# A router that works in its logits' PSUM bank, with a new table of step places

### What does this kernel compute?

```python
h = layernorm(x) * (1 + ca) + sa
x = x + ga * mamba(h)          # in_proj, 4-tap conv, silu, selective scan
                               # over 16 states of 512 channels, gate, out_proj
h = layernorm(x) * (1 + cb) + sb
x = x + gb * moe(h)

# moe(h), for each token:
g = sigmoid(h @ gate_w.T)                  # 16 experts
topv, topi = top_k(g, 4)
combine[topi] = topv / sum(topv)           # 0 for the other 12
out = shared(h) + sum_e combine[e] * expert_e(h)
```

### Which lines change?

Three things are changed.

The router's intermediate values move. The exponential is written back into the PSUM bank of the logits, and the sigmoid, the equality mask and the ranks take the next three groups of 64 columns of that bank; three grids stay in SBUF. The bank is released by the router's last instruction and no longer by the exponential. The wait for the previous chunk's router falls away, as its values have a bank of their own.

TensorE's `keep_awake` matmuls, ten ahead of the first `y_t` and eight ahead of the first `h2_t` of each chunk, are taken out.

All constants of the step places are replaced (about 100 lines of tables, of which the first are shown). The order of the steps on every engine, and the bank that each use gets, follow from them.

```diff
-LEAD_P0, LEAD_P, LEAD_M = 16.5692, 7.9826, 18.1414
-TICK, ROUTED, UNITS_END = 1.4598, 16.0092, 63.8809
-SOFT = 45.3931
-Z_AHEAD, Y_SOON, Y_LATE = 0.8485, -5.3218, 0.8267
-SLOT = 70.5981
...
+LEAD_P0, LEAD_P, LEAD_M = 15.0144, 7.9431, 36.0807
+TICK, ROUTED, UNITS_END = 1.4518, 15.9615, 63.7567
+SOFT = 45.5768
+Z_AHEAD, Y_SOON, Y_LATE = 0.1288, 0.8173, 0.4752
+SLOT = 69.4835
+SHIFT = {"a_made": -23.732, "b_load": -3.163, "b_store": 2.67, "c_add": 0.947, "c_scale": 0.664, "carry": 0.647, "constants": 1.787,
...
-         "op": ("op_gate", "x1"), "logit": ("logit_exp",), "expert_in": ("e_tanh", "e_act", "e_mul"), "w_t": ("w_evac",),
+         "op": ("op_gate", "x1"), "logit": ("logit_exp", "router"), "expert_in": ("e_tanh", "e_act", "e_mul"), "w_t": ("w_evac",),
...
-        g_sb = sb("g_sb", [P, NJ, NE])
-        rt = [sb(f"rt{n}", [P, NJ, NE]) for n in range(4)]
+        raised, above, below = (sb(name, [P, NJ, NE]) for name in ("raised", "above", "below"))
...
                     def logit_exp(t):
                         key = ("logit", t)
                         ac.wait_ge(*bank_full(key))
-                        if nM(t):
-                            ac.wait_ge(sem["router_done"], nM(t))
-                        ac.activation(g_sb[:, :, :], bank(key)[:, 0:NJ * NE].rearrange("p (j e) -> p j e", j=NJ), ACT.Exp, scale=-1.0 / LIFT).then_inc(bank_read(key)[0], 1)
...
-                        v.wait_ge(sem["const_made"], 6)
-                        above, equal, rank, g = rt[0], rt[1], rt[2], rt[3]
+                        key = ("logit", t)
+                        exped, g, equal, rank = (bank(key)[:, n * NJ * NE:(n + 1) * NJ * NE] for n in range(4))
+                        grid = [place.rearrange("p (j e) -> p j e", j=NJ) for place in (exped, g, equal, rank)]
                         count, total = rt_small
-                        v.wait_ge(*bank_read(("logit", t)))
-                        done(v.tensor_scalar(g_sb[:, :, :], g_sb[:, :, :], 1.0, None, ALU.add))
-                        done(v.reciprocal(g[:, :, :], g_sb[:, :, :]))
+                        v.wait_ge(sem["logit_exped"], nM(t) + 1)
+                        done(v.tensor_scalar(raised[:, :, :], grid[0], 1.0, None, ALU.add))
+                        done(v.reciprocal(grid[1], raised[:, :, :]))
                         for j in range(NJ):
-                            last = v.max(top[:, j, :], g[:, j, :])
+                            last = v.max(top[:, j, :], grid[1][:, j, :])
                             if j < NJ - 1:
                                 last.then_inc(sem["router_step"], 1)
                                 own[0] += 1
                         done(last)
                         fourth = top[:, :, TOPK - 1:TOPK].broadcast_to([P, NJ, NE])
-                        done(v.tensor_tensor(above[:, :, :], g[:, :, :], fourth, ALU.is_gt))
-                        done(v.tensor_tensor(equal[:, :, :], g[:, :, :], fourth, ALU.is_equal))
+                        done(v.tensor_tensor(above[:, :, :], grid[1], fourth, ALU.is_gt))
+                        done(v.tensor_tensor(grid[2], grid[1], fourth, ALU.is_equal))
                         done(v.reduce_sum(count[:, :], above[:, :, :], axis=AX.X))
-
-                        done(v.tensor_tensor_scan(rank[:, :, :].rearrange("p j e -> p (j e)"), restart[:, :, :].rearrange("p j e -> p (j e)"),
-                                                  equal[:, :, :].rearrange("p j e -> p (j e)"), 0.0, ALU.mult, ALU.add))
-                        done(v.tensor_tensor(rank[:, :, :], rank[:, :, :], count[:, :].unsqueeze(2).broadcast_to([P, NJ, NE]), ALU.add))
-                        done(v.tensor_scalar(rank[:, :, :], rank[:, :, :], TOPK + 0.5, None, ALU.is_lt))
-                        done(v.tensor_tensor(equal[:, :, :], equal[:, :, :], rank[:, :, :], ALU.mult))
-                        done(v.tensor_tensor(above[:, :, :], above[:, :, :], equal[:, :, :], ALU.add))
-                        done(v.tensor_tensor(g[:, :, :], g[:, :, :], above[:, :, :], ALU.mult))
-                        done(v.reduce_sum(total[:, :], g[:, :, :], axis=AX.X))
+                        if nM(t) == 0:
+                            v.wait_ge(sem["const_made"], 6)
+                        done(v.tensor_tensor_scan(rank, restart[:, :, :].rearrange("p j e -> p (j e)"), equal, 0.0, ALU.mult, ALU.add))
+                        done(v.tensor_tensor(grid[3], grid[3], count[:, :].unsqueeze(2).broadcast_to([P, NJ, NE]), ALU.add))
+                        done(v.tensor_scalar(below[:, :, :], grid[3], TOPK + 0.5, None, ALU.is_lt))
+                        done(v.tensor_tensor(grid[2], grid[2], below[:, :, :], ALU.mult))
+                        done(v.tensor_tensor(above[:, :, :], above[:, :, :], grid[2], ALU.add))
+                        done(v.tensor_tensor(grid[1], grid[1], above[:, :, :], ALU.mult))
+                        done(v.reduce_sum(total[:, :], grid[1], axis=AX.X))
                         done(v.reciprocal(total[:, :], total[:, :]))
 
                         if nM(t):
                             v.wait_ge(*bank_full(("w_t", last_mix(t))))
-                        v.scalar_tensor_tensor(weigh[:, :, :], g[:, :, :], 0.5 / LIFT ** 2, total[:, :].unsqueeze(2).broadcast_to([P, NJ, NE]),
-                                               ALU.mult, ALU.mult).then_inc(sem["router_done"], 1)
+                        v.scalar_tensor_tensor(weigh[:, :, :], grid[1], 0.5 / LIFT ** 2, total[:, :].unsqueeze(2).broadcast_to([P, NJ, NE]),
+                                               ALU.mult, ALU.mult).then_inc(bank_read(key)[0], 1)
...
                     def y_t(t, j):
-                        if j == 0:
-                            keep_awake(("y_t", t, 0), 10)
                         pe.wait_ge(sem["y_gated"], NJ * nM(t) + j + 1)
                         pe.wait_ge(*bank_room(("y_t", t, j)))
                         for n in range(NB):
                             last = pe.matmul(bank(key)[:, 0:DM], yT[:, j % 2, b, :], out_sb[:, b, :], start=(b == 0), stop=(b == NB - 1))
                         last.then_inc(bank_full(key)[0], 1)
 
-                    def keep_awake(key, n):
-
-                        pe.wait_ge(*bank_room(key))
-                        for _ in range(n):
-                            pe.matmul(bank(key)[:, 0:2 * P], in_w16[0][:, 0, 0:P], in_w16[0][:, 0, 0:2 * P], start=True, stop=True)
-
                     def h2_t(t, k):
-                        if k == 0:
-                            keep_awake(("h2_t", t, 0), 8)
                         pe.wait_ge(sem["x1_normed"], NJ * (nM(t) + 1))
                         pe.wait_ge(*bank_room(("h2_t", t, k)))
                         for n in range(NJ):
                         last.then_inc(bank_full(key)[0], 1)
 
                     def w_t(t):
-                        pe.wait_ge(sem["router_done"], nM(t) + 1)
+                        pe.wait_ge(*bank_read(("logit", t)))
```

More of the change, by code:

```diff
@@ L162 @@
-PLACE = {"b_load_0": 0.352, "b_load_1": 3.063, "b_load_2": 7.901, "b_load_3": -5.114, "b_load_4": 0.869, "b_load_5": 3.166,
[49 rows of a table removed]
-         "in_low": 0.416, "logit": 0.537, "logit_exp": 0.204, "mod_m_load": -1.192, "mod_p_load": 0.549, "op_0": 0.553, "op_1": 0.135,
-         "op_2": 0.151, "op_3": -5.521, "op_gate_0": -0.207, "op_gate_1": -0.256, "op_gate_2": 0.574, "op_gate_3": -9.207,
-         "out_add_0": -0.142, "out_add_1": -0.151, "out_gate_0": 0.018, "out_gate_1": -0.445, "out_store_0": 1.142, "out_store_1": 2.785,
-         "r_add": -0.421, "r_gate": 0.252, "r_load": 0.166, "r_store": 4.589, "router": -0.089, "rows_0": -0.061, "rows_1": -0.193,
[21 rows of a table removed]
@@ L237 @@
-FIRST = {"b_store": -1.691, "delta": -7.942, "dt_bias": -5.55, "dt_high": 0.322, "dt_low": 0.284, "dtp": -0.316, "du": 15.142,
-         "ein_high": 2.29, "ein_load": 1.427, "ein_low": -2.424, "h_rms": -7.043, "h_scale": -2.667, "h_square": 0.779, "hn_high": -2.392,
-         "hn_low": -2.331, "hn_t": -1.045, "in_high": 9.103, "in_low": -7.464, "r_add": -2.869, "r_gate": -3.859, "r_store": 9.187,
-         "skip": 0.46, "skip_evac": 7.151, "skip_t": 2.867, "soft_exp": 3.454, "soft_ln": 1.178, "tap": 0.991, "u": 2.33, "u_tanh": 0.596,
-         "x_load": -1.459, "x_norm": 0.639, "x_rstd": -0.049, "x_scale": 0.35, "x_shift": 0.09, "x_stat": 2.908, "xd": -5.521,
-         "xd_evac": -1.259, "xd_t": 0.226, "xd_t_evac": -0.902, "xi": -4.74, "xi_center": 1.94, "xi_copy": -0.671}
@@ L243 @@
-LAST = {"e_act": -0.086, "e_mul": 0.001, "e_tanh": 0.024, "e_weigh": 5.36, "expert_in": 0.948, "expert_out": 1.413, "h2_high": 1.147,
-        "h2_low": -2.551, "h2_scale": -1.666, "h2_t": -3.41, "logit": 1.396, "logit_exp": 0.191, "op": -0.871, "op_gate": 0.209,
-        "out_add": 1.16, "out_gate": 0.978, "out_store": -0.147, "r_load": 1.398, "router": 0.022, "w_evac": -1.369, "w_load": 2.655,
-        "w_store": 2.436, "w_t": 0.633, "x1": 0.207, "x1_norm": -3.031, "x1_rstd": -2.619, "x1_stat": 0.228, "y_evac": 0.006,
```

(49 more changed lines are left out.)

### Where does the old version spend its time?

The page is one execution under the profiler, slowest core; times in us unless marked ns, Lnnn a source line. Parts: engine busy times, 40 slices in busy tenths (PEclk is TensorE's granted clock), DMA queues, the critical chain, the costliest instruction groups (busy, mean ns, idle before and its releaser), DMA issues.

```text
span 2874.6 us, 52662 instructions
## 1 busy us (share of the span) xinstructions
PE 2407.7 (84%) x16372; PEld 1915.6 (67%) x16372; DVE 2274.8 (79%) x3495; ACT 2127.2 (74%) x4033; POOL 2400.2 (83%) x2382
## 2 busy tenths in 40 slices
PE   4557989879798897979889798988979888797989
PEld 1335767768576775857667576766857677585868
DVE  5777878788787878778787887878878787887853
ACT  4787877778687777877778787777868777786641
POOL 1887998889888898988989899898979988897942
PEclk7668999999999999999999999999999999999999
DMA  2786767867676785777768676786767777676841
GB/s 74 197 178 141 172 154 170 185 140 171 147 171 160 174 184 132 173 169 161 165 150 189 145 172 158 168 185 136 180 147 170 162 171 180 137 171 154 192 101 60
DMA packets 154565, 456.03 MB, mean 159 GB/s; under 512 B 22280, under 2 KB 24968, under 8 KB 154032
## 3 DMA queue, kind: packets, MB, share of 16 engines
q0 software_dynamic: 73728, 268.47, 49.1%
q1 hardware_dynamic: 80560, 184.20, 20.5%
HBM read 166.29 MB, written 17.87 MB: 64 GB/s over the span
## 4 chain that ended last, share of the span: by engine, by line
POOL 49%; issue 29%; DMA 10%; PE 2%; ACT 2%; DVE 2%; POOLq 1%; DVEq 0%; ACTq 0%; SPq 0%
POOL db_sb L701 26%; DMA y_sb<-c_rows 9%; POOL y_sb L713 9%; POOL act L744 7%; POOL y_sb L722 2%; POOL du_sb L688 2%; DMA w_sb<-w_dram 1%; POOL conv L679 1%; PE bank_ps L1461 1%; DVE states L1186 1%; POOLq L698 1%; PE moe_ps L1479 1%; POOL rstd L729 1%; PE bank_ps L1414 0%; ACT da_ps L945 0%
## 5 line engine op out<-in xcount | busy, mean ns | idle before, releaser
L701 POOL TENSOR_TENSOR db_sb<-du_sb,b_sb 128x512 f32<-128x512 f32 x1024 | 1653.2, 1991 | 103.8 <-DVE states L1186 103.2
L713 POOL DMA_DIRECT2D y_sb<-c_rows x512 | 745.1, 1455 | 159.7 <-DMA y_sb<-c_rows 92.9
L918 ACT ACTIVATE c_rows<-rows_ps,xd_sb 128x512 f32<-128x512 f32 x1024 | 687.0, 684 | 169.3 <-DMA y_sb<-c_rows 100.6
L744 POOL TENSOR_TENSOR act<-act,w_sb 128x256 f32<-128x256 f32 x512 | 689.3, 1515 | 119.6 <-DVE act L1273 97.2
L945 ACT ACTIVATE da_ps<-delta,a_sb 128x512 f32<-128x512 f32 x1024 | 702.9, 690 | 64.4 <-DVE states L1186 60.4
L1387 PE MATMUL rows_ps<-ident,states 128*128 128x128 f32 x4096 | 614.5, 287 | 145.2 <-DVE states L1186 91.4
L1461 PE MATMUL bank_ps<-h2T_high,ein_w_high 128*128 128x256 f16 x2304 | 638.2, 277 | 57.9 <-DVE act L1273 31.1
L1186 DVE TENSOR_TENSOR_SCAN states<-da_ps,carry,db_sb 128x512 f32<-128x512 f32 x512 | 643.9, 1274 | 26.1 <-ACT da_ps L945 18.5
L1479 PE MATMUL moe_ps<-eout_sb,act 128*128 128x256 f32 x2304 | 589.8, 388 | 75.0 <-POOL act L744 52.9
L1387 PEld LDWEIGHTS rows_ps<-ident,states 128*128 128x128 f32 x4096 | 502.1, 148 | 225.2 <-DVE states L1186 97.8
L1186 DVE TENSOR_TENSOR_SCAN states<-da_ps,db_sb 128x512 f32<-128x512 f32 x512 | 612.4, 1213 | 41.1 <-ACT da_ps L945 33.4
(11 more groups left out here) (170 smaller groups left out, 2678.5 us busy)
## 6 DMA issues: line engine op xcount, KB each, us to landing
y_sb<-c_rows POOLq DMA_DIRECT2D x512, 512.0 KB, 6.3
b_sb<-b_dram SPq DMA_DIRECT2D x128, 512.0 KB, 5.5
w_sb<-w_dram SPq DMA_DIRECT2D x256, 256.0 KB, 4.0
th_p<-x_dram SPq DMA_DIRECT2D x16, 512.0 KB, 6.9
r_dram<-conv SPq DMA_DIRECT2D x16, 512.0 KB, 2.9
x<-r_dram SPq DMA_DIRECT2D x16, 512.0 KB, 4.6
out_dram<-x SPq DMA_DIRECT2D x32, 256.0 KB, 4.7
mod_p<-mod_dram SPq DMA_DIRECT2D x7, 384.0 KB, 8.9
```

The source lines that it names most:

```text
L701: pool.tensor_tensor(db_sb[:, n % NDB, :], du_sb[:, slots[t][0][0], b, :], b_sb[:, k % NBPAIR, s % BPAIR, :], ALU.mult).then_inc(sem["scal ...
L713: pool.dma_start(y_sb[:, slots[t][0][0], CPAIR * pair:CPAIR * pair + CPAIR, :], c_rows[:, n % NCR, :, :], accum_op=ALU.add).then_inc(c_add ...
L744: pool.tensor_tensor(place, place, w_sb[:, k % NWROWS, n % WROWS, :], ALU.mult).then_inc(sem["e_weighed"], 1)
L918: ac.activation(c_rows[:, n % NCR, j % CPAIR, :], rows_ps[j % 2][:, :], ACT.Copy, scale=xd_sb[:, slots[t][0][0], j, s:s + 1]).then_inc(sem ...
```

### What were the times without the change?

| quantity | value |
|---|---|
| median of 3 runs | 2876.76 us (2871.17 to 2878.23) |
| the profiled execution's own time | 2876.35 us |
| its span in the trace | 2874.6 us |
| GpSimd (POOL) busy | 2400.2 us, 83% |
| TensorE matmul (PE) busy | 2407.7 us, 84% |
| VectorE (DVE) busy | 2274.8 us, 79% |
| ScalarE (ACT) busy | 2127.2 us, 74% |
| mean granted TensorE clock | 0.943 |
| chain of waits, by engine | POOL 49%, issue 29%, DMA 10%, others 2% or less each |

### What was predicted before the run?

GpSimd was taken to bound the steady slots; a tenth of its 383 us of idle time, 38 us, goes and half of that comes back: 2877 - 19 = 2858 us, range 2815 to 2900 us.

### Did it help?

The edit saved 3.0% of the run time.

| quantity | before | after |
|---|---|---|
| median | 2877.49 us (4 runs) | 2789.89 us (4 runs, 2789.34 to 2790.67) |
| ratio to before, 95% interval | | 0.9698 [0.9685, 0.9711] |
| span of the profiled execution | 2874.6 us | 2787.5 us |
| GpSimd busy | 2400.2 us | 2395.8 us |
| VectorE busy | 2274.8 us | 2227.7 us |

The account below looks back on a forecast made before the run.

Parts of the forecast that it names:

- The tenth and the half: GpSimd's 383 us idle ahead of three large groups: a tenth, 38 us, goes; half returns as new waits elsewhere.
- the places named for a gain: Scan-output transfers, GpSimd waiting 92.9 us, and expert steps, 97.2 us ahead of the weighing: new order can win part.
- The other place named: GpSimd's wait ahead of the experts' weighing: better places of the expert steps can win part of 97.2 us.
- counted as nothing: Router: bank held about 5 us longer a slot, and small VectorE instructions reading PSUM instead of SBUF, both priced at nothing.
- the step by which TensorE's idle wait for the router made the bank free of charge: Weights' transpose: TensorE already idles waiting for the router, 80.3 us in 16 times, so the longer held bank costs nothing.
- with the sign wrong: Keep-awake matmuls taken out: TensorE has a little less to do, where it waits for other engines anyway; no size given.
- The way to slower: Held bank leaves two for convolution and expert inputs; 2 us reach GpSimd in 16 slots: 2909 us; slower, chance 0.22.

### Why was the prediction wrong?

The direction was right, the size was not: 19 us were forecast, 88 measured, outside the range.

**What bounds the kernel.** The prediction held that GpSimd bounds the steady slots and that a gain must come out of its idle time. The runs bear this out as far as they go: its busy time changed by 4 us (2400.2 to 2395.8), its idle time in a slot went from 19.6 to 13.4 us, and the slot from 170.0 to 163.8. In a steady slot it is the busiest engine, 149.5 us before and 149.4 after, but TensorE is close behind with 147.5 and 146.5. No run made GpSimd's own work shorter, so that it alone bounds is not shown.

**The size of the new order's gain, the main miss.** The prediction let a tenth of 383 us of idle time go and half of that come back, 19 us. With the new step places alone, and nothing else changed, the kernel took 2802.0 us against 2876.0, 74 us less; GpSimd's idle time fell by 5.4 us a slot, over a quarter. This is the main cause of the measured gain. The tenth and the half came from no row; the rows gave a bound only, so the right direction owed something to luck. Of the places named for a gain one was right: the output transfers of the scan at the end of a slot. GpSimd's wait for them fell from 92.9 to 31.8 us with the places alone. The order of the loads does this: it fell from 5.6 to 2.1 us a slot with only that order new, and with only that order old it was back at 4.4. The traces suggest how: in one slot before, 2,176 KB of loads start within 7.6 us beside these transfers; after, as many start over 13.8 us, and the second load of scan rows comes only after the next scan has begun. The other place named, the wait ahead of the experts' weighing, did not move (97.2 and 97.5 us). The other part of the gain is one the prediction did not name: the wait for the scan behind the router fell from 103.2 to 69.5 us.

**Why it is the whole order.** The gain does not belong to one engine's list. With only the order of loads and stores new, the kernel gained 17 us; with only that of TensorE, ScalarE and VectorE, 37; with only GpSimd's, it lost 14. All three together gain 74. GpSimd's old list put back into the kernel with new places costs 64 us, the old order of loads 35. Read from the new list of TensorE, ScalarE and VectorE (2838.6 us): with GpSimd's new list beside it the kernel took 2837.6 us, with the new loads beside it 2866.0, and with both 2802.0. So there GpSimd's list and the loads pay only as a pair. That every engine walks its list in order and waits at the head of it is the likely reason, but no run isolates it. Which single steps of the compute engines' list carry the gain was not tried, nor the loads' and GpSimd's new orders without the compute engines'.

**The router's move, counted as nothing.** The prediction priced neither the router's small VectorE instructions nor the longer held bank. Both have a price, and in the old order the time shows no gain from the two together. VectorE's first router instruction was held for 2.07 us a chunk with all operands in SBUF and takes 0.22 us from PSUM; the router fell from 6.60 to about 4.4 us. The trace of before shows the hold: 16 instructions of 64 columns with a mean of 2072 ns. In the old order the move alone changed nothing (ratio 1.0004): the matmuls of the second convolution input waited for the router's bank, and ScalarE's wait behind them grew from 23.0 to 79.5 us. So the step by which TensorE's idle wait for the router made the bank free of charge failed: that wait belonged to the weights' transpose, and the matmul that now waited stood ahead of it in TensorE's list. With only the first addition reading PSUM and the bank released behind it, that wait was gone (23.9 us), but the router fell only to 5.98 us and the kernel gained 12 us; the bank's price by itself was not measured. Beside the new places, with the keep-awake matmuls kept, the move gains 22 us: 2802.0 to 2780.2; the router is 16 x 1.52 = 24 us shorter there (5.97 to 4.45 us).

The Trainium skill's page "SBUF — State Buffer", section "Who interferes with whom", says that a VectorE instruction with two SBUF inputs contends with a GpSimd instruction that reads SBUF, that a `tensor_scalar` in a two-port mode contends with GpSimd too, where whoever issues first holds the shared ports for the whole instruction, and that a VectorE instruction with at most one SBUF input outside these modes does not contend. The traces agree: the addition takes 0.22 us from PSUM and 2.07 us from SBUF, but 0.19 us from SBUF in the last chunk, where GpSimd ran nothing beside it; and when it alone was moved, the next comparison with two SBUF inputs took 1.38 us on the mean instead of 0.50. No run shows which mode the addition ran in.

**The keep-awake matmuls, with the sign wrong.** The prediction saw a little less work for TensorE. Taking them out cost 10 us: with them back, the changed kernel took 2780.2 us and not 2789.9. The granted clock in the stretch of the output projection (one slot) was 0.79 without and 0.90 with them, and the transposes of `h2` took 427 against 347 ns on the mean. They sat in waits, as the prediction said, but the matmuls behind those waits ran at a higher granted clock with them.

**The way to slower** (the longer held bank costs 2 us a slot) was, by the waits, a real cost in the old order, about as large as the router's gain. The new order avoided it: ScalarE's wait for that convolution input was 12.1 us with the new places and the router in SBUF, and 10.9 us after.

The account: -74 for the places, -22 for the router beside them, +10 for the matmuls taken out: -86 of the 88 measured. The rest is the kernel before itself, whose median was 2877.5 us beside the changed kernel and 2876.0 in these comparisons.

### What carries over to other kernels?

A wholly new order of steps cannot be priced as a share of the idle time of one engine; where each engine waits at the head of its own list, a wait that a new order clears at one place can come back at another. Here the new loads cleared most of the wait for output transfers whenever they were tried, and were worth between a loss of 27 us and a gain of 35, by the lists beside them. A tiny instruction with a mean of ten times its smallest time is being held by something, and a buffer held longer is free only if nothing stands in the list ahead of the wait that seems to cover it. Before idle-looking matmuls are taken out, read the granted clock of the matmuls behind them.

### What did the runs show of the hardware?

VectorE's hold-up beside GpSimd moves along. With the first of the router's instructions taken off SBUF, the comparison behind the reciprocal and the maxima, with both inputs in SBUF, went from 0.50 to 1.38 us on the mean; with the sigmoid, the equality mask and the ranks in PSUM the whole router took between 4.41 and 4.66 us in all 16 chunks, against 4.30 to 8.00 us before.

Small matmuls in a wait raised the granted clock of the stretch behind them from 0.79 to 0.90, and with it the time of the kernel fell by 0.3%, although they kept TensorE busy for 3.2 us a chunk (288 of them, 51.4 us in all).
